# Graph attention in phases: the predecessor-free part of a phase worked one phase ahead, with two homes for its results

**Profile.** One profiled execution on the slowest core, in us unless ns is written; L12 is line 12 of the kernel. 1 busy time (PEld: TensorE's weight loads), 2 busy tenths in 40 slices (PEclk: granted clock), 3 DMA queues, 4 the chain that ended last, 5 costly groups with the idle time before them and its releaser, 6 DMA issues.

```text
span 2573.9 us, 30846 instructions
## 1 busy us (share of the span) xinstructions
PE 1804.2 (70%) x6492; PEld 1197.8 (47%) x6492; DVE 1191.1 (46%) x4897; ACT 816.6 (32%) x2587; POOL 1281.9 (50%) x1347
## 2 busy tenths in 40 slices
PE   7677677666679989996666666652566776767774
PEld 3334444443344444443343334331465675656764
DVE  4299988885344333401111111133554455544455
ACT  4144334332232323340000000000444655446554
POOL 1277777777100000017777777724777765655200
PEclk9897777877789989985555555555555555555555
DMA  7133333332303132152212222113223222222000
GB/s 231 66 99 100 94 93 94 93 93 87 121 1 159 60 153 113 60 222 53 53 52 53 52 53 53 53 32 98 70 70 85 70 61 58 60 71 56 21 1 26
DMA packets 77229, 201.84 MB, mean 78 GB/s; under 512 B 28114, under 2 KB 38411, under 8 KB 73748
## 3 DMA queue, kind: packets, MB, share of 16 engines
q0 software_dynamic: 42528, 87.58, 13.6%
q1 hardware_dynamic: 24532, 89.77, 9.3%
q10 hardware_dynamic: 10016, 22.65, 2.4%
HBM read 149.41 MB, written 50.49 MB: 78 GB/s over the span
## 4 chain that ended last, share of the span: by engine, by line
PE 44%; DVE 25%; DMA 13%; issue 7%; POOL 7%; ACT 3%; DVEq 0%; SPq 0%; ACTq 0%; POOLq 0%
DMA big<-typed_table,code_cols 12%; PE PS L882 10%; PE PS L968 9%; POOL big L477 6%; DVE big L1225 5%; PE PS L789 4%; PE PS L721 3%; DVE big L1223 3%; DVE big L1224 3%; PE PS L969 3%; PE PS L956 2%; PE PS L782 2%; DVE big L1231 2%; PE PS L694 2%; ACT big L654 1%
## 5 line engine op out<-in xcount | busy, mean ns | idle before, releaser
L477 POOL DMA_INDIRECT big<-typed_table,code_cols x880 | 835.7, 950 | 851.3 <-DMA typed_table<-work 486.3
L789 PE MATMUL PS<-big 128*128 128x128 f32 x1760 | 544.1, 431 | 275.7 <-DMA big<-typed_table,code_cols 257.0
L789 PEld LDWEIGHTS PS<-big 128*128 128x128 f32 x1760 | 377.1, 280 | 449.9 <-issue 448.4
L492 POOL DMA_INDIRECT big<-gat_table,src_cols x440 | 436.7, 993 | 269.2 <-PE PS L969 105.1
L1231 DVE TENSOR_SCALAR big<-count_f,rel 128x128 f32<-128x128 f32 x880 | 186.9, 291 | 524.1 <-PE PS L789 524.1
L968 PE MATMUL PS<-big 128*128 128x128 f32 x880 | 340.3, 491 | 72.4 <-ACT big L654 68.5
L654 ACT ACTIVATE big<-big,xT 128x32 f32<-128x32 f32 x1760 | 375.3, 307 | 0.0
L968 PEld LDWEIGHTS PS<-big 128*128 128x128 f32 x880 | 236.5, 329 | 89.3 <-issue 89.1
L782 PE MATMUL PS<-big 128*128 128x416 bf16 x611 | 192.6, 431 | 109.3 <-DVE big L1225 71.6
L969 PEld LDWEIGHTS PS<-xT,big 128*128 128x128 f32 x880 | 240.4, 333 | 0.0
L1225 DVE TENSOR_SCALAR big<-count_h,hT 128x400 bf16<-128x400 f16 x611 | 222.7, 365 | 0.0
(11 more groups left out here) (319 smaller groups left out, 1676.2 us busy)
## 6 DMA issues: line engine op xcount, KB each, us to landing
big<-counts SPq DMA_DIRECT2D x12, 3328.0 KB, 10.4
typed_table<-work SPq DMA_DIRECT2D x50, 512.0 KB, 2.6
counts<-big ACTq DMA_DIRECT2D x49, 416.0 KB
buf<-rel_rows SPq DMA_DIRECT2D x14, 1040.0 KB, 5.8
big<-typed_table,code_cols POOLq DMA_INDIRECT x880
big<-gat_table,src_cols POOLq DMA_INDIRECT x440
gat_table<-rows SPq DMA_DIRECT2D x5, 330.0 KB, 3.1
out_dram<-rows SPq DMA_DIRECT2D x4, 320.0 KB
```

The source lines that it names most:

```text
L477: pool.indirect_dma_start(g[:, u % SG, :], None, typed_table, bass.IndirectOffsetOnAxis(ap=code_cols[:, u:u + 1], axis=0)).then_inc(arrive ...
L492: pool.indirect_dma_start(gg[:, u % GR, :], None, gat_table, bass.IndirectOffsetOnAxis(ap=src_cols[:, u:u + 1], axis=0)).then_inc(arrived[ ...
L789: pe.matmul(PS[:, ds(tile * P, P)], g[:, b, :], one[:, u % SR, :], start=False, stop=True, skip_group_check=True).then_inc(sum_done[k], 1)
```

**Starting point.**

- median of 3 runs: 2579.05 us (2577.96 to 2579.22)
- the profiled execution's own time: 2575.72 us
- span of the profile: 2573.9 us
- PE busy / PEld / DVE / ACT / POOL: 70% / 47% / 46% / 32% / 50%
- L492 POOL gather of `gat_table`, x440: 436.7 us busy, mean 993 ns
- L968 PE sum of a unit, x880 (two records each): 340.3 us busy, mean 491 ns
- L969 PE self weight of a unit, x880 (two records each): 188.0 us busy, mean 284 ns
- L654 ACT weighing, x1760 (four for each unit): 375.3 us busy, mean 307 ns
- L956 PE spread, x440: 66.0 us busy, mean 199 ns
- granted TensorE clock in the attention stage: 0.50

**Computes.**

```python
def _L3_gnn_ref(x, edge_index, W, att, bias):
    src, dst = concat(edge_index, loops)
    h = (x @ W.T).reshape(n, heads, out_ch)
    h_src, h_dst = h[src], h[dst]
    e = einsum('ehc,hc->eh', h_src, att[:, :out_ch]) + einsum('ehc,hc->eh', h_dst, att[:, out_ch:])
    e = leaky_relu(e, 0.2)
    e_max = segment_max(e, dst, n)
    alpha = exp(e - e_max[dst])
    a_sum = segment_sum(alpha, dst, n)
    alpha = alpha / maximum(a_sum[dst], 1e-10)
    out = segment_sum(h_src * alpha[..., None], dst, n)
    return out.reshape(n, heads * out_ch) + bias
...
x = _layernorm(x + _L3_gnn_ref(...))
```

**Patch.** Each phase's segments, one-hot for the spreads, node values, logits and self terms are worked during the phase before; phase 0 has them ahead of the loop. The tiles that this part leaves (`same`, `reset`, `in_first`, `in_last`, `off_first`, `off_last`, `final`, `logit`, `self_l`, `f8`) and the weights `ab_e` exist twice, one for even and one for odd phases. The six groups of sums have 4, 6, 6, 6, 5, 5 units instead of 12, 5, 5, 4, 3, 3, and the last group of a phase is summed behind the weights of the next one. The rescaling of the column that two phases share moves into the following phase, and one load of the tile registers serves 16 spreads instead of 8.

```diff
-S_GROUPS = (12, 5, 5, 4, 3, 3)
+FRONT = ("spread0", "spread1", "self", "logits")
+BACK = ("carry_top", "back_top", "carry_sum", "back_sum", "weights")
+MIXED = ("carry_top", "back_top", "spread0", "spread1", "carry_sum", "self", "back_sum", "logits", "weights")
+S_GROUPS = (4, 6, 6, 6, 5, 5)
...
+        same, reset = ([take(P + 2) for take in (vee, extra)] for _ in range(2))
+        in_first, in_last, off_first, off_last, final, logit, self_l = ([take(P) for take in (vee, extra)] for _ in range(7))
+        f8, ab_e = ([take(2 * P) for take in (vee, extra)] for _ in range(2))
...
 # ScalarE
+            def keep_self(p):
+                act.wait_ge(scratch_ready, step_of(p, "self"))
+                act.activation(self_l[p % 2], scratch(0, P), ACT.Copy).then_inc(scratch_read, 1)
+
+            keep_self(0)
             for p in range(PHASES):
-                act.wait_ge(scratch_ready, STEPS * p + 3)
-                act.activation(self_l, scratch(0, P), ACT.Copy).then_inc(scratch_read, 1)
-                if p > 0:
-                    for q in range(3):
-                        weigh(group_units(p - 1, q))
+                weigh(p - 1, 0)
+                weigh(p - 1, 1)
                 act.wait_ge(exp_in, p + 1)
                 act.activation(ew, ew, ACT.Exp)
                 act.activation(few_e, few[:, 0:12], ACT.Exp).then_inc(exp_done, 1)
-                if p > 0:
-                    for q in range(3, 6):
-                        weigh(group_units(p - 1, q))
-                act.wait_ge(scratch_ready, STEPS * p + 9)
-                act.activation(ab_e, scratch(0, 2 * P), ACT.Copy).then_inc(scratch_read, 1)
-                act.wait_ge(scratch_read, STEPS * p + 9)
-            weigh(phase_units(PHASES - 1))
+                weigh(p - 1, 2)
+                if p + 1 < PHASES:
+                    keep_self(p + 1)
+                weigh(p - 1, 3)
+                weigh(p - 1, 4)
+                act.wait_ge(scratch_ready, step_of(p, "weights"))
+                act.activation(ab_e[p % 2], scratch(0, 2 * P), ACT.Copy).then_inc(scratch_read, 1)
+                weigh(p - 1, 5)
+                act.wait_ge(scratch_read, step_of(p, "weights"))
+            for q in range(6):
+                weigh(PHASES - 1, q)
...
 # TensorE
+            spreads(0)
+            turn_self(0)
+            turn_logits(0)
             for p in range(PHASES):
-                pe.wait_ge(hotT_ready, p + 1)
-                spread(p, 0, units[0:16])
-                spread(p, 0, units[16:])
-                pe.wait_ge(operand_ready, ready + 1)
-                scratch_free()
-                pe.transpose(scratch(0, P), f8[:, P:2 * P], identf[:, :]).then_inc(scratch_ready, 1)
-                sums_between(0)
-                pe.wait_ge(operand_ready, ready + 2)
-                scratch_free()
-                pe.transpose(scratch(0, P), cur, identf[:, :]).then_inc(scratch_ready, 1)
-                sums_between(1)
...
                 to_row(0, top_f[:, P - 1:P])
                 to_row(P, top_b[:, 0:1]).then_inc(scratch_ready, 1)
-                sums_between(2)
+                node_sums(p - 1, 0)
...
                 to_col(0, m_out[:, 0:P])
                 to_col(1, m_out[:, P:2 * P]).then_inc(scratch_ready, 1)
-                sums_between(3)
+                node_sums(p - 1, 1)
+                if more:
+                    spreads(p + 1)
+                node_sums(p - 1, 2)
...
                 to_row(0, sum_f[:, P - 1:P])
                 to_row(P, sum_b[:, 0:1]).then_inc(scratch_ready, 1)
-                sums_between(4)
+                if more:
+                    turn_self(p + 1)
+                node_sums(p - 1, 3)
...
                 to_col(2, s_out[:, 2 * P:3 * P]).then_inc(scratch_ready, 1)
-                sums_between(5)
+                if more:
+                    turn_logits(p + 1)
+                node_sums(p - 1, 4)
...
                 pe.transpose(scratch(0, P), ab[:, 0:P], identf[:, :])
                 pe.transpose(scratch(P, P), ab[:, P:2 * P], identf[:, :]).then_inc(scratch_ready, 1)
+                node_sums(p - 1, 5)
...
 # VectorE: the same bodies, in this order
+            segments(0)
+            keep_spread(0, 0, 16)
+            keep_spread(0, 1, 16)
+            node_values(0)
+            edge_logits(0)
+            keep_logits(0)
             for p in range(PHASES):
-                segments(p)
-                node_values(p)
...
+                row_flags(p)
                 if p > 0:
                     dve.tensor_copy(edge(m_in_f, 0), edge(was_m, GP))
+                    rescale(p - 1)
+                rows_in(p, "carry_top", m_in_f, m_in_b)
...
+                ones_for(p - 1, 1)
+                if more:
+                    segments(p + 1)
...
                 dve.tensor_tensor(ew[:, 0:P], logit[k], top, ALU.subtract)
                 dve.tensor_tensor(ew[:, P:2 * P], self_l[k], top, ALU.subtract).then_inc(exp_in, 1)
+                ones_for(p - 1, 2)
+                if more:
+                    keep_spread(p + 1, 0, 16)
+                    keep_spread(p + 1, 1, min(16, len(phase_units(p + 1)) - 16))
                 dve.wait_ge(exp_done, p + 1)
                 ... the two scans of the sums
+                if more:
+                    node_values(p + 1)
+                ones_for(p - 1, 3)
...
                 ins.then_inc(operand_ready, 1)
+                ones_for(p - 1, 4)
+                if more:
+                    edge_logits(p + 1)
                 dve.wait_ge(scratch_ready, step_of(p, "back_sum"))
...
+                if more:
+                    keep_logits(p + 1)
                 ... the last operation on ab
+                ones_for(p - 1, 5)
+                ones_for(p, 0)
```

More of the change, by code:

```diff
@@ L62, with step_of, operand_of @@
 LOW = 1e30
-STEPS = 9
-READY = 7
-S_GROUPS = (12, 5, 5, 4, 3, 3)
+FRONT = ("spread0", "spread1", "self", "logits")
+BACK = ("carry_top", "back_top", "carry_sum", "back_sum", "weights")
+MIXED = ("carry_top", "back_top", "spread0", "spread1", "carry_sum", "self", "back_sum", "logits", "weights")
+S_GROUPS = (4, 6, 6, 6, 5, 5)
 assert TU % 8 == 0 and WUP % AN == 0 and PAD_DST // WIN == WINS - 1 and 4 * TURN == GP * PHASES and sum(S_GROUPS) == GP
+def step_of(p, name, skipped=()):
+    front = [n for n in FRONT if n not in skipped]
+    mixed = [n for n in MIXED if n not in skipped]
+    if name in FRONT:
+        return front.index(name) + 1 if p == 0 else len(front) + len(mixed) * (p - 1) + mixed.index(name) + 1
+    here = mixed if p < PHASES - 1 else BACK
+    return len(front) + len(mixed) * p + here.index(name) + 1
+def operand_of(p, name):
+    return step_of(p, name, ("spread0", "spread1"))
 def over_blocks(eng, total, size, step):
@@ L186, in vee, with extra @@
             return xT[:, taken[0] - n:taken[0]]
[L188 to L191, removed]
+        later = [0]
+        def extra(n):
+            later[0] += n
+            return work[:, later[0] - n:later[0]]
+        same, reset = ([take(P + 2) for take in (vee, extra)] for _ in range(2))
+        in_first, in_last, off_first, off_last, final, logit, self_l = ([take(P) for take in (vee, extra)] for _ in range(7))
+        f8, ab_e = ([take(2 * P) for take in (vee, extra)] for _ in range(2))
+        cur = vee(P)
+        top_f, top_b, top, ew, sum_f, sum_b, zed, ab = vee(P), vee(P), vee(P), vee(2 * P), vee(P), vee(P), vee(P), vee(2 * P)
         pre = sum_f
@@ L645, in _, with weigh @@
             relational(GROUPS, last=True)
-            def weigh(units):
-                for u in units:
+            def weigh(p, q):
+                if p < 0:
+                    return
+                for u in group_units(p, q):
                     if u >= WR:
@@ L653, in weigh @@
                         here = slice(HEAD_F * h, HEAD_F * (h + 1))
-                        last = act.activation(wm[:, u % WR, here], gg[:, u % GR, here], ACT.Copy, scale=ab_e[:, GP * h + u % GP:GP * h + u % GP + 1])
+                        last = act.activation(wm[:, u % WR, here], gg[:, u % GR, here], ACT.Copy,
+                                              scale=ab_e[p % 2][:, GP * h + u % GP:GP * h + u % GP + 1])
                     last.then_inc(weighted, 1)
+            def keep_self(p):
+                act.wait_ge(scratch_ready, step_of(p, "self"))
+                act.activation(self_l[p % 2], scratch(0, P), ACT.Copy).then_inc(scratch_read, 1)
+            keep_self(0)
             for p in range(PHASES):
-                act.wait_ge(scratch_ready, STEPS * p + 3)
-                act.activation(self_l, scratch(0, P), ACT.Copy).then_inc(scratch_read, 1)
-                if p > 0:
-                    for q in range(3):
-                        weigh(group_units(p - 1, q))
+                weigh(p - 1, 0)
+                weigh(p - 1, 1)
                 act.wait_ge(exp_in, p + 1)
@@ L940, in _, with scratch_free, spread, node_sums @@
             pe.wait_ge(rows_ready3, GROUPS)
[L943 to L950, removed]
```

(166 more changed lines are left out.)

59 lines of the change are left out of this document (19 added, 40 removed).

**Outcome.** Run time went down by 2.6%.

The changed kernel takes 2511.36 us (median of 4 runs, 2510.62 to 2513.01) against 2578.51 us before (4 runs), a ratio of 0.974 with a 95% interval of 0.972 to 0.976. The profiled execution took 2513.01 us. TensorE's granted clock in the phases is 0.50, the level of 1.2 GHz, before and after.

The account below looks back on a forecast made before the run. TensorE's in-order queue was taken to set the phase, 45.4 us. Terms +19, -11 x 8.1 (89), -17 and +4 gave about -83 us, so 2496; possible missed waits made it 2498 us, between 2476 and 2532.

Parts of the forecast that it names:

- the last phase: Final phase of the attention stage: works nothing ahead and falls to about 34 us, 17 less.
- The forecast's cause: Head of each attention phase: moved into the phase before, between sums, so VectorE's share disappears behind TensorE; TensorE's does not.
- ScalarE's stand: Head of each phase before the change: ScalarE, and with it the sums, stands still for 13.32 us.
- the tail: After the last weights: five units of the last phase but one fall behind them, so it grows by 4.3 us.
- The phase of 45.4 us: One attention phase, transpose of the weights to the next: 27.4 + 7.5 + 10.5 us, about 8 less than a full phase.
- 27.4 us of units: Units within a phase: 0.85 us for a unit of four activations, 27.4 us for 32.
- 7.5 us for the two spreads: Two spreads in TensorE's queue, with a wait for the first reduction between them: about 7.5 us a phase.
- 10.5 us for small handoffs: Eight small transposes and row or column turns with their handoffs in each phase: estimated at 10.5 us.
- the forecast of -83 us: Whole kernel: sum of +19, -11 x 8.1 (89), -17 and +4, about -83 us, so 2496 us.
- The second weights: Start of the stage: phase 1's logits needed before phase 0's weights, gathers land 41.65 us later; about 19 us delay.
- to idle some 9 us for the self terms: ScalarE in each phase of the changed kernel: still idles some 9 us, costing TensorE only about 1 us.
- The rival: Front's waits stay exposed in TensorE's and VectorE's in-order queues; phase keeps 53 us, 2602 us total; slower 0.04.

**Why the total came as forecast and the named cause did not.**

**The outcome and its main cause.** The kernel fell from 2578.5 to 2511.4 us because TensorE, whose in-order queue sets the length of a phase, lost two waits in each of eleven phases: 4.8 us for VectorE's one-hot of the next phase and about 3 us for units that ScalarE weighs only behind the exponentials. Its waits fell from 15.3 to 8.5 us a phase (167.9 and 93.4 us in eleven), and the phase from 53.5 to 47.0 us: 72 us, and 17 us more in the last phase. 21 us went into later weights of phase 1 (3.5 of them a stage that began later in this execution) and 5 into a longer tail.

**The forecast's cause, that the head is taken off the sums by working it one phase ahead, failed as the reason of the gain.** It began from ScalarE's stand of 13.3 us at the head of each phase. With the head put back between the phases and all else of the change kept, the kernel took 2500.3 us; with the last five units ahead of the weights again, so that weights need no second home, 2500.0 us; with both undone 2497.4 us. The change's two named parts together cost 14 us here: without them, counted from the first gather, the weights of phase 1 come 13 us earlier, the eleven phases together are 6 us shorter and the tail is 5 us shorter, while the last phase is 10 us longer. ScalarE's stand remained, 10.2 us, and using half of it gave 8 us: it was a symptom, not what set the phase. Whether the two parts alone, with the old groups and the rescaling where it was, would have removed the waits too was not run. So the runs show that they were not needed, not that they could not have done it.

**What did it instead** are the smaller edits that came along. With the new group sizes alone the kernel before took 2560.0 us and kept both waits (4.75 and 3.11 us). Before, VectorE rescaled a shared column, which waits for the last sum of a phase, found the next segments, set row flags, and only then made the one-hot; three units of sums behind the sums' return did not bridge that. Ten units there need the rescaling out of the way: with the sums of the kernel before placed at these later handoffs it took 2582.5 us with the rescaling where it was, and 2542.4 us with the rescaling behind the one-hot, which removes that wait. The rescaling moved alone, with three units there, took 2569.1 us. The remaining 45 us to 2497.4 us I read from the traces and did not isolate in a run of its own: at 2542.4 us ScalarE weighs four units ahead of the exponentials, TensorE has summed them all and waits 3.6 us; at 2497.4 us it weighs ten, six are left to sum meanwhile, and the phase falls from 49.4 to 46.1 us. In eleven phases TensorE's waits named after ScalarE's weighing fall from 46.3 to 2.7 us between these two kernels, while waits of 12.2 us for the rescaling come in.

**The phase of 45.4 us, the term that was mis-sized.** It was summed along TensorE's queue: 27.4 us of units, 7.5 us for the two spreads, 10.5 us for small handoffs. It measured 47.0 us: in a phase read piece by piece (from 2177.39 us on) the units take 27.8 us, the spreads 8.2 us up to the first sum behind them, and the handoffs 10.9 us. Each piece was sized too small, the spreads most. The 1.6 us in each of eleven phases make 17 us, about what separates the forecast of -83 us from the measured -67. The largest stalls within these pieces are loads of tile registers, which the sum did not name: the queue stands at a wait for the scratch bank, then loads up to sixteen registers, and TensorE starves meanwhile (1.92 us between the spreads with the reduction in it, 1.55 us behind them, 1.15 us behind the logits, where the profile names ScalarE). With these loads ahead of the waits the phase took 43.0 us and the kernel 2467.9 us, the two spreads 5.8 us. So the loads cost 4.0 us a phase, more than the 1.6 us that were missing. That fits a rule of the Trainium skill, Perfetto Trace Analysis, section Sequencer Loop: an engine's sequencer pushes engine instructions into a queue, while a control instruction starts executing in microcode. The trace agrees, if the register load and the wait are such control instructions: behind the maxima's return, where the wait was over before the sums queued ahead were done, the next six sums follow with no idle time; behind a blocking wait the loads cost 4.0 us a phase in all.

**The other terms held.** The second weights were forecast about 19 us later, since logits of phase 1 now wait for gathers that land 41 us behind those of phase 0; they came 21.2 us later, or 17.7 counted from the first gather. The last phase, which works nothing ahead, was forecast at 34 us and took 34.1. The tail was forecast 4.3 us longer and was 5.2. ScalarE was forecast to idle some 9 us for the self terms at about 1 us of TensorE's time; it was 10.2 us, and TensorE waited 1.29 us.

**Why the total still came out near.** The forecast was 2498 us. The sum went along TensorE's queue and took its other waits as gone, without saying which edit removes them. That they went is owed at least in part to edits that it gave no price, the groups and the rescaling, so for the cause the nearness of the total is luck: the kernel without either named part, 2497.4 us, lies nearer to the forecast than the changed one. The rival, a phase that keeps its 53 us, stayed away because the one-hot and the exponentials are bridged, in the changed kernel by sums and spreads behind the maxima's return.

**What to carry to other kernels.**

Where one in-order queue sets the time, count its waits site by site and ask at each which units stand behind the handoff, already prepared; a long stand of the engine that feeds it can be nearly free, as ScalarE's of 10.2 us was here. When a change has several parts, undo the named ones first: the gain may belong to an operation that merely moved out of another's way. In a queue that blocks on semaphores, try register loads ahead of the wait: here that gave 43 us.

**What the runs showed of the hardware.**

Register loads behind a blocking wait on TensorE's queue cost 4.0 us a phase (47.0 against 43.0 us). The profile marks them "issue" or puts them down to an engine that had finished: at the wait of 1.15 us before 2173.11 us, ScalarE had weighed the unit that it names by about 2169.4 us (an estimate: 44 activations in the 9.42 us from 2163.43 us, of which that unit ends with the 28th), and the wait was gone with the loads moved. A bias addition of 3.5 us on VectorE lengthened one phase by 3.4 us in the kernel before (56.7 against 53.2 us), and by as much with the head put back between the phases (49.6 against 46.2 us). In the changed kernel it cost nothing (47.0 us): VectorE still waits 2.7 us for TensorE's last sum behind it, and 6.0 us in the next phase. So working ahead does take VectorE's time off the path, though in these kernels that was not what the gain came from.
